# A group's output projection starts with seven of its eight batches; x turns, router and one FFN step change places among the next group's queries

## The edit

At the border, TensorE projects heads 0 to 4 of the first half for the seven batches that are in place, then turns the eighth output, projects heads 5 to 9 for the seven, waits for the eighth, projects heads 0 to 9 for it alone, and goes on with heads 10 to 15 for all eight; the second half stays as it was. The turns of x come after query head 4 instead of 6, and the logits after head 8 instead of 10. On VectorE the heads 10 to 15 are spread among the router's steps, the last two behind the gate; on TensorE `hidden(1)` comes after the turns of the gate where there is a next group.

```diff
+ROUTER_HEADS = {3: (10,), 4: (11,), 6: (12, 13)}
+PROJ_OUT, PROJ_BACK = 5, 10
-        ROOT_AT, TURN_X_AT, LOGITS_AT, ROUTER_AT = 2, 7, 11, 14
+        ROOT_AT, TURN_X_AT, LOGITS_AT = 2, 5, 9
 ...
 # ScalarE
-                    queries(g + 1, range(TURN_X_AT, ROUTER_AT))
+                    queries(g + 1, range(TURN_X_AT, LOGITS_AT))
                 act.wait_ge(logits_full, g + 1)
 ...
-                    queries(g + 1, range(ROUTER_AT, H))
+                    queries(g + 1, range(LOGITS_AT, H))
 ...
 # VectorE
-                    queries(g + 1, range(TURN_X_AT, ROUTER_AT))
+                    queries(g + 1, range(TURN_X_AT, LOGITS_AT + 1))
 ...
                 def step(ins, n):
                     ins.then_inc(r_step, 1)
+                    if has_next:
+                        queries(g + 1, ROUTER_HEADS.get(n, ()))
                     dve.wait_ge(r_step, r0 + n)
 ...
-                if has_next:
-                    queries(g + 1, range(ROUTER_AT, H))
 ...
                 s.then_inc(gate_ready, 1)
+                if has_next:
+                    queries(g + 1, range(H - 2, H))
                 dve.wait_ge(g_full, g + 1)
 ...
 # TensorE
+                def project(k, heads, batches):
+                    for h in heads:
+                        ot = [q_all[:, batches, p, h * T:(h + 1) * T] for p in range(2)]
+                        mm = product(banks[k][:, batches.start * T:batches.stop * T],
+                                     [n_[:, h, k * 128:(k + 1) * 128] for n_ in n_hl], ot,
+                                     h == 0 and batches.start == 0, h == H - 1, skip_group_check=True)
+                    return mm
+                pe.wait_ge(ot_in, (g + 1) * (GB - 1) * 32)
+                project(0, range(0, PROJ_OUT), slice(0, GB - 1))
                 for j in range(N_O):
                     take("out", j, g, GB, 0, 0, next_turn0 - N_O, j + 1)
+                project(0, range(PROJ_OUT, PROJ_BACK), slice(0, GB - 1))
                 pe.wait_ge(a_used, next_turn0)
-                pe.wait_ge(ot_in, (g + 1) * (GB - 1) * 32)
+                project(0, range(0, PROJ_BACK), slice(GB - 1, GB))
                 for k in range(KD):
-                    for h in range(H):
-                        ot = [q_all[:, :, p, h * T:(h + 1) * T] for p in range(2)]
-                        mm = product(banks[k][:, 0:GT], [n_[:, h, k * 128:(k + 1) * 128] for n_ in n_hl], ot,
-                                     h == 0, h == H - 1)
-                    mm.then_inc(proj_full, 1)
+                    project(k, range(0 if k else PROJ_BACK, H), slice(0, GB)).then_inc(proj_full, 1)
 ...
                 hidden(0)
-                if has_next:
-                    pe.wait_ge(q_ready, (g + 1) * H + H)
-                hidden(1)
+                if not has_next:
+                    hidden(1)
                 pe.wait_ge(gate_ready, g + 1)
                 for t in range(NT):
                     mm = nc.tensor.transpose(a_ps[:, 0, t * TT:(t + 1) * TT], g_pad[0:TT, t, :], id_sb[0:TT, 0:TT])
                 mm.then_inc(g_full, 1)
+                if has_next:
+                    pe.wait_ge(q_ready, (g + 1) * H + H)
+                    hidden(1)
```

## The program it belongs to

```python
# cut: layernorm has no weights; softmax over 1500 context tokens
x = x + tanh(g_xattn) * xattn(layernorm(x), ctx)       # softmax(q k / sqrt(128)) v, then @ Wo
h = layernorm(x)
scores = sigmoid(h @ gate_w.T)                          # 8 experts
w, idx = top 2 of (scores + router_bias), w normalised  # per token
out  = sum over experts of gate * (silu(h @ W1) * (h @ W3)) @ W2
out += (silu(h @ sw1.T) * (h @ sw3.T)) @ sw2            # shared experts
x = x + tanh(g_ffn) * out
```

## Where the time went without the edit

| what | value |
|---|---|
| time, median of 3 runs | 1643.05 us (1641.69 to 1644.5) |
| profiled execution, own time | 1641.89 us |
| profiled execution, span | 1640.2 us |
| TensorE (PE) busy | 1541.1 us, 94% |
| VectorE (DVE) busy | 1210.7 us, 74% |
| ScalarE (ACT) busy | 991.5 us, 60% |
| GpSimd (POOL) busy | 974.6 us, 59% |
| chain that ended last | PE 82%, DVE 11%, ACT 4%, issue 3% |
| mean granted TensorE clock | 0.977 of full speed |

### Profiler output for the unedited kernel

The page is one execution under the profiler, slowest core; times in us unless marked ns, Lnnn a source line. Parts: engine busy times, 40 slices in busy tenths (PEclk is TensorE's granted clock), DMA queues, the critical chain, the costliest instruction groups (busy, mean ns, idle before and its releaser), DMA issues.

```text
span 1640.2 us, 35700 instructions
## 1 busy us (share of the span) xinstructions
PE 1541.1 (94%) x14916; PEld 1147.6 (70%) x14916; DVE 1210.7 (74%) x2664; ACT 991.5 (60%) x1409; POOL 974.6 (59%) x490
## 2 busy tenths in 40 slices
PE   6799999989999999998899999998989999999878
PEld 4377777764667777785567777777556777778645
DVE  5788888845788888863688888884478888887255
ACT  5677777763157777774317777776414777777321
POOL 0588888850048888882007888885102888889300
PEclk9799999999999999999999999999999999999979
DMA  9112222211012221221002122221100122221000
GB/s 322 54 55 67 62 67 68 65 24 43 1 42 59 71 59 55 66 55 54 1 1 66 55 66 65 66 68 33 43 1 23 55 74 64 70 55 21 4 1 12
DMA packets 85185, 87.44 MB, mean 53 GB/s; under 512 B 58656, under 2 KB 76288, under 8 KB 85024
## 3 DMA queue, kind: packets, MB, share of 16 engines
q1 hardware_dynamic: 79456, 79.65, 17.0%
q10 hardware_dynamic: 5568, 5.51, 1.2%
HBM read 70.46 MB, written 1.84 MB: 44 GB/s over the span
## 4 chain that ended last, share of the span: by engine, by line
PE 82%; DVE 11%; ACT 4%; issue 3%; DMA 0%; POOL 0%; POOLq 0%; DVEq 0%; SPq 0%
PE o_ps L1054 26%; PE sc_ps L1032 24%; PE sc_ps L955 15%; PE a_ps L1006 7%; PE a_ps L955 5%; DVE sc_ps L788 2%; ACT p_f L528 2%; DVE xn L731 2%; DVE o_f L770 1%; PE o_ps L1006 1%; PE a_ps L1010 1%; DVE q_all L720 1%; PE sc_ps L970 1%; PE o_ps L1178 1%; DMA q_all<-in_wqT 0%
## 5 line engine op out<-in xcount | busy, mean ns | idle before, releaser
L426 POOL TENSOR_TENSOR p_hl<-p_f,p_hl 125x896 f16<-125x896 f32 x384 | 720.5, 1891 | 467.5 <-ACT p_f L528 464.2
L1054 PEld LDWEIGHTS o_ps<-keys,p_hl 125*128 125x128 f16 x9216 | 547.0, 97 | 88.5 <-POOL p_hl L426 21.1
L1054 PE MATMUL o_ps<-keys,p_hl 125*128 125x129 f16 (+4 forms) x9216 | 577.3, 213 | 11.6 <-ACT o_f L540 7.6
L1032 PE MATMUL sc_ps<-q_all,keys 128*125 128x448 f16 x2304 | 543.9, 357 | 13.9 <-ACT p_f L528 13.9
L788 DVE SCALAR_TENSOR_TENSOR sc_ps<-sc_ps,mask_c,shift_b 125x896 f32<-125x896 f32 x384 | 444.3, 1157 | 96.3 <-PE sc_ps L1032 84.4
L523 ACT ACTIVATE p_hl<-sc_ps 125x896 f16<-125x896 f32 x384 | 352.2, 917 | 258.0 <-DVE sc_ps L788 258.0
L731 DVE CUSTOM_DVE_ANT_0 xn<-a_ps,mask_b 128x500 f32<-128x500 f32 x609 | 395.5, 674 | 73.3 <-PE a_ps L1006 50.1
L1032 PEld LDWEIGHTS sc_ps<-q_all,keys 128*125 128x125 f16 x2304 | 296.5, 137 | 123.9 <-ACT p_f L528 25.5
L528 ACT ACTIVATE p_f<-sc_ps 125x896 f32<-125x896 f32 x384 | 350.9, 914 | 0.0
L1006 PE MATMUL a_ps<-keys,q_all 128*128 128x500 f16 x609 | 231.3, 381 | 6.9 <-DVE maxes L731 2.5
L632 ACT ACTIVATE p_f<-sc_ps 128x448 f32<-128x448 f32 x56 | 30.4, 543 | 211.6 <-PE sc_ps L955 211.6
(11 more groups left out here) (141 smaller groups left out, 1285.0 us busy)
## 6 DMA issues: line engine op xcount, KB each, us to landing
ct_f<-in_ctxT SPq DMA_DIRECT2D x32, 750.0 KB, 4.2
c_f<-in_ctx SPq DMA_DIRECT2D x32, 750.0 KB
mask_u<-in_maskT SPq DMA_DIRECT2D x32, 187.5 KB
q_all<-in_wqT SPq DMA_DIRECT2D x2, 1024.0 KB, 9.4
keys<-in_wo SPq DMA_DIRECT2D x2, 1024.0 KB, 10.7
p_f<-in_x ACTq DMA_DIRECT2D x4, 448.0 KB, 3.7
xg<-in_x ACTq DMA_DIRECT2D x4, 448.0 KB, 3.9
out<-xg ACTq DMA_DIRECT2D x4, 448.0 KB, 3.2
```

The source lines that it names most:

```text
L426: nc.gpsimd.tensor_tensor(p_hl[0:SP, k % NPB, 1, :], p_f[0:SP, k % 2, :], p_hl[0:SP, k % NPB, 0, :], ALU.subtract).then_inc(p_ready, 1)
L1032: mm = nc.tensor.matmul(sc_ps[k % 2][0:SP, a, 0:HALF], ct[u][kp][:, keys_k], q_all[:, b % GB, qp, a * HALF:(a + 1) * HALF], start=n_pass = ...
L1054: mm = nc.tensor.matmul(o_ps[:, bank, at:at + c1 - c0], p[:, q], cv[u][0:SP, k, c + c0:c + c1], start=k == 0 and t in (0, 3) and n == 0, s ...
```

## Expected

The prediction took TensorE to bound the borders, with few waits for VectorE and ScalarE. Its terms, 8.5 + 5.7 + 2, made about 16 us, so 1627 us, range 1619 to 1637.

## Measured

Run time went down by 1.8%.

The change took 1613.88 us (median of 4 runs, 1612.01 to 1617.03) against 1642.72 us before: a ratio of 0.9824, 95% interval 0.9809 to 0.984, 28.8 us faster. The profiled execution took 1612.01 us.

What follows compares the result with a forecast made beforehand.

Steps and rivals of the forecast that it cites:

- the 14.2 us that were summed for it: Moved work at the borders: 8.5 us from the projection plus 5.7 us from queries and router.
- What bounds the borders: At the borders, TensorE works almost without pause, waiting only for VectorE and ScalarE; filling those waits comes directly off the path.
- all four waits that it named: TensorE's border waits: last normalised output 1.8 us, its turned copy 1.6, last query head 1.8, gate 1.2.
- The projection: Projection at four borders: 3.4 us of waits covered, 1.05 us added; net 2.3 us a border, about 8.5 us.
- The eighth batch's 30 narrow matmuls: In the projection: 1.8 us at about 0.06 us each, against 0.7 us saved, so 1.05 us added.
- the wait of the next x turns: After the projection: the next x arrives later, costing perhaps 0.3 us a border.
- Queries, router and second FFN step: Three borders: waits for last query head and gate mostly go; net about 1.9 us each, 5.7 us in all.
- The wait at the earlier x turns: In the queries: the earlier x turn meets xn, finished about 1 us after head 4 ends.
- The clock: Third border's projection had mean granted clock 0.76 after idling; steadier work may return some 2 us over the run.
- The way to lose: Heads spread through router steps delay the gate, x turn's wait exceeds 1 us, clock drops follow: near 1646 us; slower 0.04.

## Looking back

### Why the prediction was right in its mechanism and too small in its size

The kernel became 28.8 us faster (1642.72 to 1613.88 us), where 16 us were forecast. The main cause, in two parts: about 17.4 us is useful work that now runs in TensorE's waits at the borders, and about 11 us is TensorE's clock, which no longer falls to 1.2 GHz at the three inner borders and in the last group's projection. The parts are told apart by a kernel in the old order whose TensorE only multiplied constants during those waits: it took 1628.78 us against 1643.01 us, 14.2 us faster with nothing moved. In its trace the three inner borders (from the last weighted sum of a group to the first of the next) took 117.1 us each and the stretch behind the last weighted sum 99.2 us, against 118.8, 120.1, 122.6 and 101.6 us before (12.6 us more in sum) and 112.5, 112.4, 112.6 and 97.3 us after the change (15.8 us less in sum). It also kept the clock at the FFN's start of the last group, which the change does not; the same work took 7.49 us there against 9.15 us. So 1.7 of the 12.6 us of clock are not the change's, and as much is added to its moved work: 10.9 us and 17.5 us. Stage by stage, at full clock, the moved work comes to 17.4 us (below). Against the forecast, moved work was 3 us more than the 14.2 us that were summed for it, and the clock 9 us more than its 2 us.

- **What bounds the borders.** The forecast said that TensorE works through them almost without a pause and that filling its waits comes off the path. Right: all four waits that it named (1.8, 1.6, 1.8 and 1.2 us) are gone at the inner borders, and the borders are shorter by what was filled, less the new waits for x.
- **The projection, forecast 8.5 us over four borders.** At full clock in both, from the last weighted sum to the projection's end, it gave 2.4 us at each border with a next group (23.4 us with the constants, 21.0 us after) and 3.6 us at the last (22.7 and 19.0 us), 10.8 us. Two terms were mis-sized. The eighth batch's 30 narrow matmuls were priced at 0.06 us each, from matmuls of 129 columns; they took 0.026 us each, so the 1.05 us that the forecast added was in truth about 0.1 us. Against that, the wait of the next x turns was forecast at 0.3 us and took 0.9 to 1.1 us: TensorE now arrives before the layer norm has ended.
- **Queries, router and second FFN step, forecast 5.7 us.** At the first border, the projection's return to the first down step fell from 33.4 to 31.2 us at full clock, 2.2 us, so 6.6 us over three borders. The wait at the earlier x turns, forecast at 1 us, was 0.7 us at each of the three.
- **The clock, forecast 2 us.** This step failed. The forecast took one stretch of 10 us at a mean of 0.76 as the whole clock loss; 2 us is about what that one stretch cost. Before, half clock stood behind waits in five of six stretches, two at each inner border: granted clocks with means of 0.93 and 0.87 over 26 us in the projection of the second and third border, 0.94, 0.94 and 0.89 over 30 us at the FFN's start. By these means TensorE had 24 us at half clock there, an estimated loss of 12 us if TensorE had set the pace throughout. Measured with the constants, the three inner borders gave back 10.2 us. At the last border the change gained 1.5 us in the projection and lost 0.8 us again at half clock in the first FFN steps, which makes 10.9 us.
- **The way to lose.** The heads spread among the router's steps did not delay the gate: its values were ready 51.0 us after the last weighted sum at the first border before, and 44.4 us after it at the same border of the changed kernel; 2.4 us of the difference is the projection's.

With the projection's new order alone the kernel took 1623.28 us; with the new order of x turns, router and second FFN step alone it took 1634.19 us, both against 1643.01 us. The projection is thus the larger part, 19.7 of 28.5 us, and clock is a good share of that, since the moved work gives 10.8 us of it. The projection ran at full clock wherever its waits were filled. In the kernel with only the other order new, where they were not filled, it had half-clock stretches at every border.

The Trainium skill, in "TensorE: Matmul & The Clock Gate", section "Wait — 56ns, not 53.3ns?", gives a floor of about 25 ns between the starts of matmuls, however few their columns; this trace agrees, with 26 ns between narrow ones of 56 columns. The same page of the Trainium skill, section "A second HAM failure mode: psum-queue depth-cycling", tells of a kernel whose clock moved between its two levels because of short, frequent idle between groups of matmuls. The trace of the kernel before is in line with that: at the inner borders no wait was over 1.9 us, and the clock still fell.

Left open: why the same waits cost the clock at some borders and not at others. For instance, the FFN's start lost it at two of three inner borders with the order of x turns, router and second FFN step alone new, and at none in the whole change, though its order of work is the same in both. Also open is why the clock of the first 80 us differed (0.83 before, 0.87 after) in code that is unchanged, which goes with the 1.5 us by which the first border began earlier.

### What to carry to other kernels

A wait on a busy TensorE costs its own length and, where several short ones stand close together, it can cost a stretch at half clock behind them as well, as in five of six stretches here. Read the granted clock of every such stretch, not of one, before sizing a change that fills waits. Whether the clock is part of a gain can be measured by itself: leave the order alone and let TensorE multiply constants into a free bank during the wait. Narrow matmuls that finish a late piece of a sum can be nearly free (thirty took 0.78 us here), so a product may start with what is in place.

### What the runs showed of the hardware

At the third border of the kernel before, behind waits of 1.0, 1.8 and 1.6 us with 1.4 us of weighted sums and 0.95 us of turns between them, TensorE ran the next matmuls at half clock (0.58 instead of 0.35 us for one of 448 columns). At the first border of the same execution, behind the same waits, the projection ran at full clock (mean 1.00, against 0.87 at the third). The start-to-start time of 56-column matmuls, with a weight load for each, was 26 ns at full clock, as the first rows of the eighth batch at the first border after show (three matmuls in 0.08 us).

```profile
359.38 0.21 PE L959 MATMUL sc_ps<-q_all,n_hi 128*128 128x56 f16 x2
359.44 0.19 PE L959 MATMUL sc_ps<-q_all,n_lo 128*128 128x56 f16 x1
359.46 0.21 PE L959 MATMUL sc_ps<-q_all,n_hi 128*128 128x56 f16 x2
```
